# Four edits to the starts of stages and to one cast in an eight-layer kernel

## What was changed

- Plain FFN: the norm block ahead of it also splits the first weight unit and the first group of activations (WHI, XHI on ACT; WLO in quarters on POOL between its powers; XLO on DVE).
- Modulated FFN: the product h @ A moves to the start of the causal attention, where PE makes it ahead of everything else and ACT scales and stores it (A2T); the load and split of B move to that block too, on POOL. In the FFN, MH is made group by group on DVE, which also takes the second half of the first WLO and the first XLO from POOL.
- Last attention: the centring of weights and biases comes first, and the clearing and filling of the pads behind it.
- Quantised FFN: the cast of the clipped hidden row to bf16 (HQ) moves from DVE to ACT; the row before it, Y, gets two buffers.

```diff
+                    if split:
+                        dve.wait_ge(x_hi.sem, x_hi.at(0, 1))
+                        dve.tensor_tensor(XLO[:, 0, :, :], XNT[:, :, 0:GT], XHI[:, 0, :, :].bitcast(F32), ALU.subtract).then_inc(x_lo.sem, 1)
...
+                        def w_low(n):
+                            cols = slice(n * HALF // 2, (n + 1) * HALF // 2)
+                            return pool.tensor_tensor(WLO[:, 0, cols], unit[:, cols], WHI[:, 0, cols].bitcast(F32), ALU.subtract)
+
                         for g in range(TURNS):
                             ln_rstd(pool, ln_var.at(0, g + 1), g * GROUP, GROUP).then_inc(ln_power.sem, 1)
+                            if split and g == 1:
+                                pool.wait_ge(w_hi.sem, w_hi.at(0, 1))
+                                w_low(0)
+                            if split and g == 2:
+                                w_low(1).then_inc(w_lo.sem, 1)
+                        if split:
+                            pool.wait_ge(w_hi.sem, w_hi.at(0, 2))
+                            w_low(2)
+                            w_low(3).then_inc(w_lo.sem, 1)
...
+                    if split:
+                        act.wait_ge(w_loaded[fs].sem, 32)
+                        for j in range(2):
+                            act.copy(WHI[:, 0, j * HALF:(j + 1) * HALF], unit[:, j * HALF:(j + 1) * HALF]).then_inc(w_hi.sem, 1)
                     for g in range(TURNS):
+                        if split and g == 2:
+                            act.wait_ge(xnT_sb.sem, xnT_sb.at(0, KD))
+                            act.copy(XHI[:, 0, :, :], XNT[:, :, 0:GT]).then_inc(x_hi.sem, 1)
...
+                    if causal:
+                        sp.dma_start(modb[:, :], modb_in).then_inc(modb_loaded.sem, 16)
...
+                    if causal:
+                        pool.wait_ge(modb_loaded.sem, 16)
+                        pool.tensor_copy(BM[:, :], modb[:, :]).then_inc(a2_gain.sem, 1)
+                        pool.wait_ge(a2_gain.sem, a2_gain.at(0, 2))
+                        mid = slice(32, 32 + RANK)
+                        pool.tensor_tensor(BM[mid, :], modb[mid, :], BM[mid, :].bitcast(F32), ALU.subtract)
...
+                    if causal:
+                        pe.wait_ge(a2_gain.sem, a2_gain.at(0, 1))
+                        for g in range(TURNS):
+                            for k in range(KD):
+                                ins = pe.matmul(PS[g][0:MODK, :], wk(s, "a2", KD)[:, k, :], XNT[:, k, g * GT:(g + 1) * GT],
+                                                start=(k == 0), stop=(k == KD - 1))
+                            ins.then_inc(a2_ps.sem, 1)
+                        pe.wait_ge(a2_sb.sem, a2_sb.at(0, TURNS))
...
-                    dve.memset(qp[:, :, :, MR:SL].bitcast(F32), 0.0)
-                    dve.memset(kp[:, :, :, MR:SL].bitcast(F32), 0.0).then_inc(zeroed.sem, 1)
-                    dve.wait_ge(zeroed.sem, zeroed.at(0, 1))
-                    dve.wait_ge(pool_step.sem, pool_step.at(0, VINIT))
...
+                    if not seg:
+                        clear_pads()
+                        dve.wait_ge(pool_step.sem, pool_step.at(0, VINIT))
                     if seg:
 
                         dve.wait_ge(w_loaded[s].sem, 32)
-                        for r in range(3):
-                            dve.tensor_copy(kp[:, r, :, MR:MR + NM], w(s, "segc").unsqueeze(1).broadcast_to([P, NH, NM]))
-
-                        for r in range(3):
-                            for a in range(2):
-                                ins = dve.tensor_copy(v1[:, r, :, a * (V // 2) + HD],
-                                                      w(s, "segc")[:, 2 * a:2 * a + 1].broadcast_to([P, NH]))
                         ch = Chain(dve, dve_step)
                         ch.step(dve.memset(SEGT[:, :].bitcast(F32), 0.0))
                         ch.step(dve.memset(BROWS[P // 2:P, 2 * DIM:3 * DIM].bitcast(F32), 0.0))
...
                         ch.close()
+                        dve.wait_ge(pool_step.sem, pool_step.at(0, VINIT))
                         dve.sem_inc(gained.sem, 1)
+                        clear_pads()
+                        for r in range(3):
+                            dve.tensor_copy(kp[:, r, :, MR:MR + NM], w(s, "segc").unsqueeze(1).broadcast_to([P, NH, NM]))
+                        for r in range(3):
+                            for a in range(2):
+                                dve.tensor_copy(v1[:, r, :, a * (V // 2) + HD], w(s, "segc")[:, 2 * a:2 * a + 1].broadcast_to([P, NH]))
...
-                        gained_parts = [(wk(s, n, KD), "ln1") for n in ("wq", "wk", "wv")] + [(wk(s, "a2", KD), "ln2")]
+                        gained_parts = [(wk(s, n, KD), "ln1") for n in ("wq", "wk", "wv")]
...
+                    if causal:
+                        act.wait_ge(w_loaded[s].sem, 32)
+                        a2 = wk(s, "a2", KD)
+                        for c in range(KD):
+                            ins = act.activation(a2[:, c, :], a2[:, c, :], ACT.Copy, scale=w(s, "ln2")[:, c:c + 1])
+                        ins.then_inc(a2_gain.sem, 1)
+                        for g in range(TURNS):
+                            act.wait_ge(a2_ps.sem, a2_ps.at(0, g + 1))
+                            act.activation(A2T[:, g * GT:(g + 1) * GT], PS[g][0:MODK, :], ACT.Copy, scale=0.1).then_inc(a2_sb.sem, 1)
...
+        def normed_ffn(s, tg_norm, tg):
+            split = split_tiles()
+            norm_block(tg_norm, stats=True, split=(s, split))
+            ffn_block(s, "plain", 1, tg, split=split)
...
-                    if mod:
-
-                        for g in range(TURNS):
-                            for k in range(KD):
-                                ins = pe.matmul(PS[4 + g][0:MODK, :], wk(s, "a2", KD)[:, k, :], XNT[:, k, g * GT:(g + 1) * GT],
-                                                start=(k == 0), stop=(k == KD - 1))
-                            ins.then_inc(q_ps.sem, 1)
-                        pe.wait_ge(qk_pad.sem, qk_pad.at(0, 1))
...
+                                if a == 0 and f == 0:
+                                    pe.wait_ge(qk_pad.sem, qk_pad.at(0, g + 1))
                                 pe.matmul(bank[:, :], BM[:, at:at + P], MH[:, g * GT:(g + 1) * GT],
                                           start=True, stop=False)
...
                     def first():
-                        w_high(0, 0)
-                        x_high(0)
-                        w_high(0, 1)
+                        if not split:
+                            w_high(0, 0)
+                            w_high(0, 1)
+                            x_high(0)
...
                     def first():
-                        w_low(1, 0, 0)
-                        x_low(1, 0)
-                        w_low(2, 0, 1)
+                        if not split:
+                            w_low(1, 0, 0)
...
-                    if mod:
-
+                    def first_low():
+                        dve.wait_ge(w_hi.sem, w_hi.at(0, 2))
+                        dve.tensor_tensor(WLO[:, 0, HALF:], raw[0][:, HALF:], WHI[:, 0, HALF:].bitcast(F32), ALU.subtract).then_inc(w_lo.sem, 1)
+                        dve.wait_ge(x_hi.sem, x_hi.at(0, 1))
+                        dve.tensor_tensor(XLO[:, 0, :, :], XNT[:, :, 0:GT], XHI[:, 0, :, :].bitcast(F32), ALU.subtract).then_inc(x_lo.sem, 1)
+
+                    last = slice(64, MODK)
+                    for g in range(TURNS if mod else 0):
                         mch = Chain(dve, p_norm)
-                        dve.wait_ge(modb_loaded.sem, 16)
-                        mch.link(dve.tensor_copy(BM[:, :], modb[:, :]))
-                        mid, last = slice(32, 32 + RANK), slice(64, MODK)
-                        mch.step(dve.tensor_tensor(BM[mid, :], modb[mid, :], BM[mid, :].bitcast(F32), ALU.subtract))
-                        for g in range(TURNS):
-                            dve.wait_ge(q_ps.sem, q_ps.at(0, g + 1))
-                            m = MODT[:, g * GT:(g + 1) * GT]
-                            mch.step(dve.scalar_tensor_tensor(out=m, in0=PS[4 + g][0:MODK, :], scalar=0.1, in1=m,
-                                                              op0=ALU.mult, op1=ALU.mult))
-                        mch.settle()
-                        mch.link(dve.tensor_copy(MH[:, :], MODT[:, :]))
-                        dve.tensor_tensor(MH[last, :], MODT[last, :], MH[last, :].bitcast(F32),
-                                          ALU.subtract).then_inc(qk_pad.sem, 1)
+                        mch.n = 2 * g
+                        m, mh = (t[:, g * GT:(g + 1) * GT] for t in (MODT, MH))
+                        mch.link(dve.tensor_tensor(m, m, A2T[:, g * GT:(g + 1) * GT], ALU.mult))
+                        mch.link(dve.tensor_copy(mh, m))
+                        dve.tensor_tensor(mh[last, :], m[last, :], mh[last, :].bitcast(F32), ALU.subtract).then_inc(qk_pad.sem, 1)
+                        if g == 0:
```

(94 more changed lines are left out.)

1 line of the change is left out of this document (removed).

## The computation

```python
x = x + tanh(g_ffn[0])   * _L0_ffn_ref(_layernorm(x), w1, w2, w3)     # quantised
x = x + tanh(g_ffn[1])   * _L1_ffn_ref(_layernorm(x), ...)            # modulated
x = x + tanh(g_ffn[2])   * _L2_ffn_ref(_layernorm(x), ...)            # plain
x = x + tanh(g_xattn[3]) * _L3_xattn_ref(_layernorm(x), ctx_1024, ...)

# L0_ffn: hidden width 704
bitlinear = lambda x, w: einsum('bsd,hd->bsh', act_quant(x), weight_quant(w))
h = silu(bitlinear(x, w1)) * bitlinear(x, w3)
return bitlinear(h, w2)      # act_quant: clip(round(x * s), -128, 127) / s
# L1_ffn: A is 256x16, B is 16x1024
attn = _attention(_rmsnorm(hidden_states, ln1_w), Wq, Wk, Wv, Wo)   # causal, 16 heads
mod = 0.1 * tanh(attn @ A)
h = _rmsnorm(residual, ln2_w)
gate = silu(h @ W_in_base.T + mod * (h @ A) @ B)
return residual + (gate * (h @ W_up_base.T)) @ W_down.T
# L2_ffn: 256 -> 1024 -> 256
return (silu(x @ w_gate.T) * (x @ w_up.T)) @ w_down.T
# L3_xattn: 16 heads of 16; q and k get a LayerNorm per head
q = _ln((x @ Wq + bq).reshape(b, s1, H, HD), qn_w, qn_b)
k = _ln(k_of(y[:, :-16]), kn_w, kn_b); k_dca = _ln(k_of(y[:, -16:]), kn_dca_w, kn_dca_b)
return (_attn(q, k, v) + _attn(q, k_dca, v_dca)) @ Wo + bo
```

## Where the time went without the edit

| What | Value |
|---|---|
| Measured, median of 3 | 2557.39 us |
| Profiled execution | 2558.21 us, span 2556.5 us |
| PE busy | 2255.3 us (88%), 15966 matmuls |
| DVE, ACT, POOL busy | 1670.3, 1119.0, 696.8 us |

### One profiled run, no edit

One profiled execution on the slowest core, in us unless ns is written; L12 is line 12 of the kernel. 1 busy time (PEld: TensorE's weight loads), 2 busy tenths in 40 slices (PEclk: granted clock), 3 DMA queues, 4 the chain that ended last, 5 costly groups with the idle time before them and its releaser, 6 DMA issues. The chain is left out here.

```text
span 2556.5 us, 46417 instructions
## 1 busy us (share of the span) xinstructions
PE 2255.3 (88%) x15966; PEld 1834.5 (72%) x15967; DVE 1670.3 (65%) x3860; ACT 1119.0 (44%) x2336; POOL 696.8 (27%) x624
## 2 busy tenths in 40 slices
PE   5999666999993999898799999969769997899998
PEld 3677444999993777587599899858647776756667
DVE  5777687788886444467688888756747764522227
ACT  2565643444441555221677777622136652122211
POOL 2000101333321000221555555432245513410014
PEclk7999887999996999899899999979879995999999
DMA  2000121100001000000100000010000004311112
GB/s 87 6 6 5 51 81 66 54 10 4 9 1 66 1 1 1 6 1 33 67 6 6 5 4 2 1 36 1 4 3 7 5 2 188 130 42 45 45 42 83
DMA packets 36730, 77.41 MB, mean 30 GB/s; under 512 B 8816, under 2 KB 29936, under 8 KB 33472
## 3 DMA queue, kind: packets, MB, share of 16 engines
q1 hardware_dynamic: 33472, 66.62, 7.4%
q0 software_dynamic: 3072, 8.39, 1.0%
HBM read 58.48 MB, written 16.52 MB: 29 GB/s over the span
## 5 line engine op out<-in xcount | busy, mean ns | idle before, releaser
L1032 DVE TENSOR_REDUCE nmax<-PS 128x4 f32<-128x512 f32 (+1 forms) x320 | 169.1, 579 | 158.6 <-PE PS L781 156.2
L236 POOL TENSOR_TENSOR LNR<-LNV,MHALF 128x4 f32<-128x4 f32 (+4 forms) x48 | 41.4, 862 | 486.8 <-DVE LNV L230 485.8
L1154 ACT ACTIVATE pT<-PS 128x512 f32<-128x512 f32 x256 | 150.0, 600 | 41.9 <-PE PS L804 40.8
L2650 PE MATMUL PS<-EXP_routed,XT_routed 128*128 x312 | 142.5, 600 | 2.3 <-DVE XT_routed L2727 2.3
L2071 ACT ACTIVATE H<-PS 128x512 f32<-128x512 f32 x64 | 38.3, 599 | 230.7 <-PE PS L2002 230.7
L825 PE MATMUL PS<-pT,vs 128*32 128x128 f32 (+1 forms) x2048 | 123.9, 286 | 0.5 <-ACT avT L1164 0.4
L649 POOL TENSOR_TENSOR hrstd<-hvar,MHALF 128x16 f32<-128x16 f32 x32 | 92.5, 2906 | 109.6 <-DVE hvar L996 109.6
L437 PE MATMUL PS<-IDENT,xn 128*128 128x128 f32 x224 | 43.9, 381 | 86.9 <-DVE xn L367 49.0
L1286 POOL TENSOR_TENSOR WREG<-WREG,STAT 128x512 f32<-128x512 f32 x64 | 66.6, 1040 | 186.2 <-DVE STAT L1404 186.2
L1136 ACT CAST qT<-PS 128x512 fp32r<-128x512 f32 x96 | 56.3, 586 | 131.1 <-PE PS L740 131.0
L2002 PE MATMUL PS<-XHI,WHI 128*128 128x512 f32 x256 | 102.3, 400 | 12.1 <-POOL WLO L2080 11.7
(11 more groups left out here) (399 smaller groups left out, 7466.7 us busy)
## 6 DMA issues: line engine op xcount, KB each, us to landing
EXP_routed<-experts SPq DMA_DIRECT2D x8, 1536.0 KB, 11.8
WREG<-weights SPq DMA_DIRECT2D x4, 1536.0 KB, 8.4
rows_in<-ZERO SPq DMA_DIRECT2D x1, 4992.0 KB, 16.2
XG_routed<-rows_in SPq DMA_DIRECT2D x39, 128.0 KB, 2.0
rows_out<-Y_routed SPq DMA_DIRECT2D x39, 128.0 KB, 1.7
WREG<-weights SPq DMA_DIRECT2D x2, 2129.0 KB, 11.0
WREG<-weights SPq DMA_DIRECT2D x2, 2048.5 KB, 9.7
WREG<-wo SPq DMA_DIRECT2D x2, 2048.0 KB, 8.8
```

The costliest lines, as they stand in the source:

```text
L1032: ins = dve.tensor_reduce(dst, S[:, :, lo:hi], AX, ALU.max, negate=True)
L1154: act.activation(pT[:, u % PB, :], PS[2 + u % 2][:, :], ACT.Exp, scale=float(HD) ** -0.5).then_inc(p_exp.sem, 1)
L2650: ins = pe.matmul(bank[:, :], XT[:, c % 3, k, :], EXP[:, bass.ds(off + (which * GU + k * UH), UH)], start=(k == 0), stop=(k == KD - 1))
```

## Expected

The kernel leans on TensorE, but the edits act where it idles at three block starts, or where VectorE paces the quantised FFN. 9.7 + 3.0 + 4.4 + 8.4 = 25.5 us, from 2557.4 to 2532 us, range 2523 to 2542.

## Measured

Change in run time: -1.0%.

The kernel after took 2534.22 us (median of 6 runs, 2533.32 to 2543.41) against 2565.97 us for the kernel before (median of 6 runs, 2554.24 to 2568.17); the ratio, which goes by all the runs and not by the two medians, is 0.9897, with a 95% interval of 0.9872 to 0.9921. The times of both kernels lie at two levels about 10 us apart: before, two at 2554.2 and 2557.4 us and four at 2565.6 to 2568.2; after, four at 2533.3 to 2534.5 and two at 2542.9 and 2543.4. The medians are 31.8 us apart because they fall on different levels. Level against level the means differ by 21.9 us (2555.8 and 2533.9) and by 23.6 us (2566.8 and 2543.1), and this is what the change is worth.

What follows compares the result with a forecast made beforehand.

Steps and rivals of the forecast that it cites:

- Plain FFN, forecast 9.7: Start of the plain FFN: nearly all of TensorE's 11.69 us wait for the split goes; 9.7 us gained.
- the step that GpSimd beside VectorE would stretch the norm by about 1 us: Norm block ahead of the plain FFN: POOL beside VectorE may stretch the norm by about 1 us.
- Modulated FFN, start forecast 8 us into the block: Modulated FFN: first matmul 8 us in instead of 15.5, after WLO shared by POOL and VectorE, then XLO; 7.2 gained.
- A colder clock was to cost 0.8 more: Modulated FFN start: 0.8 us taken off the 7.2 gained, the clock being colder after a longer idle.
- Products ahead of the causal attention, forecast to cost 3.4: Causal attention start: 9.79 us of products stand ahead, where PE is idle for only 8.92 us; cost 3.4 us.
- the steps given, 4.6 less 1: Causal attention: first projection pushed from 808.9 to about 813.5 by cold clock, scaling of A and ScalarE copies; warmer clock returns 1.
- Net of both places the forecast was 3.0: Modulated FFN start and causal attention together: 7.2 gained, less 0.8 for the clock and 3.4 for the products; net 3.0 us.
- Last attention, forecast 4.4: Last attention: centring begins at once instead of 4.45 us later, pads are filled while PE projects; 4.4 us gained.
- The step that the centring would only start sooner: Last attention: the centring begins at once instead of 4.45 us later, within the 4.4 us gain.
- Quantised FFN, forecast 8.4: Quantised FFN: VectorE loses 0.56 us from each of 16 batches, ScalarE takes the cast; 8.4 us gained.
- the forecast 4.05: Quantised FFN: new period about 4.05 us; ScalarE's round takes about 3.5, so VectorE still sets the pace.
- The feared way to a slower kernel: ScalarE paces quantised FFN (6 us lost), norm and FFN starts gain only 3, products cost 6: about 2562 us; slower 0.01.

## Afterwards

### Why the prediction was right, and which of its terms were off

The main cause of the gain is that work of VectorE, GpSimd and ScalarE went out of the way of an idle TensorE at the start of three blocks, and out of VectorE's turn in a fourth. The traces show 22.9 us of it: 7.8 at the plain FFN, 7.6 at the modulated FFN, 7.2 in the quantised FFN, 3.6 at the last attention, less 2.4 at the causal attention and 0.9 inside two FFNs. TensorE's busy time stayed (2255.3 and 2256.9 us).

The forecast was 25.5 us, from 2557.4 to 2532 us, and 2534.22 us were measured. That the time came out 2 us off is in part luck. The runs of both kernels lie at two levels about 10 us apart. The 2557.4 us belonged to the lower one, and four of the six runs after the change did too; had their median fallen on the upper level, it would have been 2543 us, outside the stated range of 2523 to 2542. At one level the gain was 21.9 to 23.6 us. The ratio of 0.9897 stands for 26 us because four of the six runs before were at the upper level and two of the six after; with the same shares after as before, the means would be 23.1 us apart, an estimate from the times of the two levels.

Term by term:

- Plain FFN, forecast 9.7, measured 7.8 at the start, with 0.7 given back inside. The mechanism was right: with the splits put back at the start of the FFN, on GpSimd alone, TensorE waited 11.70 us at this place again. Mis-sized was the step that GpSimd beside VectorE would stretch the norm by about 1 us. (11.69 us less 1 is also 10.7 and not 9.7; the other 1 us was not accounted for.) VectorE's last group of four batches took 4.13 us instead of 1.38, because two splits of 3.62 us on GpSimd together ran beside it; with those held back until VectorE had finished, it took 1.38 us and the FFN began 0.8 us sooner. Besides, ScalarE's table load for silu (1.28 us at 1682.12 us) now comes only when the first gate is there; before the change it lay beside the split, ahead of the first matmul.
- The Trainium skill, page "SBUF — State Buffer", section "Who interferes with whom", says that VectorE and GpSimd share a pair of ports under an exclusive lock, and that the one that issues second waits for the whole instruction of the other. The trace agrees to 0.14 us at the modulated FFN: VectorE's half of WLO took 1.76 us with GpSimd idle and 3.92 us when it began 2.30 us ahead of the end of GpSimd's half, where the wait and the work make 4.06.
- Modulated FFN, start forecast 8 us into the block, measured 7.98, and the gain is 7.6 instead of the 7.2 put down, since 15.5 less 8 is 7.5. A colder clock was to cost 0.8 more; from the first matmul to the second one with B it was 4.98 us instead of 4.75, so 0.2.
- Products ahead of the causal attention, forecast to cost 3.4 (the steps given, 4.6 less 1, make 3.6), measured 2.4. The products could begin only 2.4 us into the block and took 8.76 us, so the first projection came 4.2 us later; behind them the projections ran at the higher clock (1.13 us for four matmuls instead of 2.05), and that gave back 1.8. Net of both places the forecast was 3.0 and the measure 5.0.
- The move of the products is the part of this edit that does not pay. With only the products put back at the FFN, its first matmul still came 9.0 us into the block, the attention began 3.0 us sooner, and that part of the kernel was 3.3 us shorter than with the change. With only the first splits back on GpSimd, the first matmul came at 11.6 us. So sharing the splits brings 3.6 us. The other 4.0 are left for the split of B in the attention, the modulator made group by group and the products; these were not taken back one by one, but before the change GpSimd's last split ended 12.1 us into the block and TensorE waited until 15.6 for VectorE's MH, about 3.5 us more.
- Last attention, forecast 4.4, measured 3.6. The step that the centring would only start sooner was short by its own length, 8.6 us instead of 7.6, since it now lies beside GpSimd's clearing and its work on the bias. With the pads first again the start was 3.6 us later and the centring 7.6 us.
- Quantised FFN, forecast 8.4, measured 7.2. VectorE kept the pace as forecast, with a period of 4.06 us against the forecast 4.05, and ScalarE waited for VectorE's Y 15.3 us in sum. (0.56 us for each of 16 batches would be 9.0; 8.4 is that of 15.) The forecast left out both ends: early on VectorE waited 0.52 us for the projection of the first batch, which took 1.46 us in both kernels but began later with the cast on ScalarE, and the last cast takes 0.88 us on ScalarE instead of 0.53. With the cast back on VectorE, the period was 4.62 us and the block 7.2 us longer. The higher clock after the change is not the cause: before it, a batch took 4.62 us at a clock of 1.00 as at 0.50.

The errors lie on both sides: 1.9 and 0.7 us at the plain FFN, 0.8 at the last attention and 1.2 in the quantised FFN too much, 2.0 at the products too little. The feared way to a slower kernel, with ScalarE as the pace of the quantised FFN, did not occur.

What stays open: the ratios of the kernels with one part taken back overlap with that of the whole change (0.9867 to 0.9928, each plus or minus 0.0024 to 0.004), so each part is shown by the length of its stretch and not by the kernel's time. Beyond the terms above and the late start behind the first attention, the traces before and after differ by 1.7 us, and this lies in untouched code. The norm ahead of the causal attention took 10.7 us after the change and 12.4 before it, at a granted clock of 0.77 and 0.50 in its last 5 us; in one later kernel with the same code it took 12.1. The cross-attention ahead of the plain FFN took 2.3 us less, and the body of the last attention and the last FFN took 1.4 and 1.9 us more. Why these vary was not tested, so the total of a pair of traces is good to a few microseconds only. The lengths of the single stretches repeat better in traces with the same code: within 0.1 us at both FFN starts and at the last attention, within 0.3 in the quantised FFN (73.6 to 73.9) and at the causal attention (13.7 to 14.0).

### What to carry to other kernels

Look at what TensorE waits for at the start of each block, and ask which engine is idle in the block before; such work could be forecast here to 2 us or better for each place, since the wait's last releaser was known and the next one behind it was worked out as well. Count the work that moves as a cost where it lands: products put in a place where TensorE idled 8.9 us still cost 2.4 us there, because they could begin only 2.4 us into the block and took 8.76. Where VectorE and GpSimd split a job at the same time, count their times one behind the other: the two halves of WLO took 3.63 us on GpSimd and 1.76 on VectorE alone, and 5.25 from the first start to the last end. The sharing still paid 3.6 us, since VectorE is the faster one. Last, look whether the times of a kernel lie at two levels before comparing medians: here that alone makes 31.8 us out of 22 to 24.

### What the runs showed of the hardware that was not expected

- TensorE's granted clock fell to 0.50, its lower level of 1.2 GHz, at about 286 us in the first attention and stayed there for about 20 us, although TensorE had been busy for 4.66 of the 5.00 us ahead of it at the higher level. The traces of four of the eight kernels have it and four do not; the quantised FFN then begins at 340.4 to 341.0 us instead of 330.2 to 331.2. In the trace after the change the fall costs 8.1 us, more than any one part of this change, and 1.4 us more had gone by before the first update of x. In the kernels whose times lie at two levels, the traced executions with the fall took upper times (2542.9, 2548.4 and 2549.6 us) and those without it lower ones (2558.2 us before the change, 2534.0 us with the pads cleared first). This makes the fall a likely cause of the two levels; for the untraced executions it is not shown. No run tells what sets it off. The Trainium skill, page "TensorE: Matmul & The Clock Gate", Part 1, has the lower level as that of an idle array and the higher as that of a busy one; the fall here was not behind an idle stretch (the longest gap in the 5 us ahead of it was 0.34 us), and the trace decides.
- GpSimd holds up VectorE also in single-input operations: four normalisations took 4.13 us instead of 1.38, and a cast of 80x512 took 2.60 us beside GpSimd's split instead of 0.42.
- The same sixteen records of products took 9.79 us at a granted clock of 0.72 and 7.07 us at 1.00, both times right behind the causal attention's own matmuls, and 8.76 us at 0.81 in front of it. So the place in the program did not settle the clock.
